# Soft-MoE down-projection from split fp32 operands, with the first layer two experts ahead

### What is the reference?

```python
logits = jnp.einsum('bnd,esd->bnes', xn, sn)
dispatch = jax.nn.softmax(logits, axis=1)
combine = jax.nn.softmax(logits.reshape(b, n, e * s), axis=-1)
slots = jnp.einsum('bnd,bnes->besd', xn, dispatch)          # b=4, n=512, d=128
h = jnp.einsum('besd,edh->besh', slots, w1) + b1[None, :, None, :]   # w1: 8 x 128 x 512
h = jax.nn.gelu(h, approximate=False)
eo = jnp.einsum('besh,ehd->besd', h, w2) + b2[None, :, None, :]      # w2: 8 x 512 x 128
out = jnp.einsum('bmd,bnm->bnd', eo.reshape(b, e * s, DIM), combine)
```

### Which lines change?

The second layer becomes three products of split operands, as the first one: high w2 with high h, remainder of w2 with high h, high w2 with remainder of h, four tiles each. ScalarE makes the high part of w2 (a ring of four), GpSimd its remainder; VectorE makes both parts of h (a ring of three), the parts of expert e+1 ahead of the bias addition of expert e. `hidden` runs two experts ahead instead of one. The token products of sequence 0 over the first three quarters of the slots move ahead of the last down-projection, and those of sequences 1 and 2 are put around the last transposes. Buffers of the token stage now share their memory with the new rings.

```diff
@@ -22,6 +22,8 @@
 HID = 4 * D
 HT = HID // P
 BS = B * S
+W2_RING = 4
+H_RING = 3
 
 LN_EPS = 1e-5
 RMS_EPS = 1e-5
@@ -144,14 +133,39 @@
         bound_row = CT[0:B, B - 1, 1, :]
         cap = CT[0:B, B - 1, 2, :]
         count = CT[0:B, B - 1, 3, :]
-        slots_sb = sb("slots_sb", [P, ET, D])
-        slotsT = sb("slotsT", [P, E, S])
         slotsT_hi = sb("slotsT_hi", [P, E, B, S], F32R)
         slotsT_lo = sb("slotsT_lo", [P, E, B, S], F32R)
         w1_sb = sb("w1_sb", [P, E, HID])
         w1_hi = sb("w1_hi", [P, E, HID], F32R)
         w1_lo = sb("w1_lo", [P, E, HID], F32R)
         w2_sb = sb("w2_sb", [P, E, HT, D])
+        eo = sb("eo", [P, ET, B, D])
+
+        with ExitStack() as tokens_only:
+
+            def tok(name, shape, dt=F32):
+                return tokens_only.enter_context(nc.sbuf_tensor(name, shape, dt))
+
+            snT = tok("snT", [P, ES])
+            snT_hi = tok("snT_hi", [P, ES], F32R)
+            snT_lo = tok("snT_lo", [P, ES], F32R)
+            z1 = tok("z1", [P, NT, D])
+            hT = tok("hT", [P, NT, P])
+            z = tok("z", [P, NT, D])
+            zT_hi = tok("zT_hi", [P, NT, P], F32R)
+            zT_lo = tok("zT_lo", [P, NT, P], F32R)
+            logits0 = tok("logits0", [P, ES])
+            cmax = tok("cmax", [P, ES])
+            nm_rows = tok("nm_rows", [P, ES])
+            Dn = tok("Dn", [P, NT, ES])
+            onehot = tok("onehot", [PL + 1, N])
+            slotsT = tok("slotsT", [P, E, S])
+            slots_sb = tok("slots_sb", [P, ET, D])
+
+        w2_hi = sb("w2_hi", [P, W2_RING, HT, D], F32R)
+        w2_lo = sb("w2_lo", [P, W2_RING, HT, D], F32R)
+        h_hi = sb("h_hi", [P, H_RING, HT, BS], F32R)
+        h_lo = sb("h_lo", [P, H_RING, HT, BS], F32R)
 
         h = C[:].rearrange("p t q -> p (t q)").rearrange("p (u j q) -> p u j q", u=2, j=HT)
 
@@ -429,6 +445,13 @@
             split_w1(B - 2)
             split_slotsT(B - 2)
             split_w1(B - 1)
+
+            for e in range(E):
+                pool.wait_ge(w2_hi_ready, e + 1)
+                if e >= W2_RING:
+                    pool.wait_ge(eoT_done, e - W2_RING + 1)
+                nc.gpsimd.tensor_tensor(w2_lo[:, e % W2_RING, :, :], w2_sb[:, e, :, :], w2_hi[:, e % W2_RING, :, :].bitcast(F32),
+                                        ALU.subtract).then_inc(w2_lo_ready, 1)
 
 
         @block.scalar
@@ -579,14 +602,24 @@
             turn(B - 1, 0)
 
 
+            def round_w2(e):
+                if e >= W2_RING:
+                    act.wait_ge(eoT_done, e - W2_RING + 1)
+                nc.scalar.activation(w2_hi[:, e % W2_RING, :, :], w2_sb[:, e, :, :], ACT.Copy).then_inc(w2_hi_ready, 1)
+
             for e in range(E):
                 if e >= 2:
-                    act.wait_ge(eoT_done, e - 1)
+                    act.wait_ge(h_lo_ready, e - 1)
                 for j in range(HT):
                     k = e * HT + j
                     act.wait_ge(h_done, k // 2 + 1)
                     nc.scalar.activation(h[:, e % 2, j, :], pL[(k // 2) % 4][:, (k % 2) * BS:(k % 2 + 1) * BS],
                                          ACT.Gelu, bias=cols[:, k:k + 1]).then_inc(gelu_done, 1)
+                if e == 0:
+                    round_w2(0)
+                    round_w2(1)
+                if e < E - 2:
+                    round_w2(e + 2)
 
 
         @block.vector
@@ -846,7 +879,19 @@
                 dve.wait_ge(eo_done, i + 1)
                 nc.vector.tensor_copy(eo[:, i, :, :], pT[i % 2][:].rearrange("p (b d) -> p b d", b=B)).then_inc(eo_ready, 1)
 
+            def split_h(e):
+                dve.wait_ge(gelu_done, HT * (e + 1))
+                if e >= H_RING:
+                    dve.wait_ge(eoT_done, e - H_RING + 1)
+                nc.vector.tensor_copy(h_hi[:, e % H_RING, :, :], h[:, e % 2, :, :]).then_inc(h_hi_ready, 1)
+                dve.wait_ge(h_hi_ready, e + 1)
+                nc.vector.tensor_tensor(h_lo[:, e % H_RING, :, :], h[:, e % 2, :, :], h_hi[:, e % H_RING, :, :].bitcast(F32),
+                                        ALU.subtract).then_inc(h_lo_ready, 1)
+
+            split_h(0)
             for e in range(E):
+                if e + 1 < E:
+                    split_h(e + 1)
                 if e >= 3 and e % 2:
                     out_eo((e - 3) // 2)
                 dve.wait_ge(eoT_done, e + 1)
@@ -1092,13 +1137,24 @@
                         last.then_inc(h_done, 1)
 
             def down(e):
-                pe.wait_ge(gelu_done, HT * (e + 1))
                 bank = pM if e % 2 == 0 else pR
+                r, u = e % W2_RING, e % H_RING
+
+                def product(n):
+                    a, c = ((w2_hi, h_hi), (w2_lo, h_hi), (w2_hi, h_lo))[n]
+                    for j in range(HT):
+                        last = mm(bank[:, 0:BS], a[:, r, j, :], c[:, u, j, :], start=(n == 0 and j == 0), stop=(n == 2 and j == HT - 1))
+                    return last
+
+                pe.wait_ge(h_hi_ready, e + 1)
                 if e >= 2:
                     pe.wait_ge(eoT_ready, e - 1)
-                for j in range(HT):
-                    last = mm(bank[:, 0:BS], w2_sb[:, e, j, :], h[:, e % 2, j, :], start=(j == 0), stop=(j == HT - 1))
-                last.then_inc(eoT_done, 1)
+                pe.wait_ge(w2_hi_ready, e + 1)
+                product(0)
+                pe.wait_ge(w2_lo_ready, e + 1)
+                product(1)
+                pe.wait_ge(h_lo_ready, e + 1)
+                product(2).then_inc(eoT_done, 1)
 
             def tr_eo(i):
                 pe.wait_ge(eoT_ready, 2 * i + 2)
@@ -1108,15 +1164,6 @@
                     last = nc.tensor.transpose(pT[i % 2][:, b * P:(b + 1) * P], eoT[:, b, i * P:(i + 1) * P], ident)
                 last.then_inc(eo_done, 1)
 
-            pe.wait_ge(slotsT_hi_ready, B)
-            hidden(0)
-            pe.wait_ge(t_out, EARLIER_USES)
-            for e in range(E):
-                if e + 1 < E:
-                    hidden(e + 1)
-                if e >= 2 and e % 2 == 0:
-                    tr_eo(e // 2 - 1)
-                down(e)
             def y_part(b, tiles):
 
                 for i in tiles:
@@ -1126,16 +1173,28 @@
                                   start=(i == 0 and t == 0), stop=(i == ET - 1 and t == NT - 1))
                 return last
 
+            pe.wait_ge(slotsT_hi_ready, B)
+            hidden(0)
+            hidden(1)
+            pe.wait_ge(t_out, EARLIER_USES)
+            for e in range(E):
+                if e + 2 < E:
+                    hidden(e + 2)
+                if e >= 2 and e % 2 == 0:
+                    tr_eo(e // 2 - 1)
+                if e == E - 1:
+
+                    pe.wait_ge(gelu_done, HT * (E - 1))
+                    y_part(0, range(ET - 1))
+                down(e)
 
             pe.wait_ge(gelu_done, E * HT)
-            y_part(0, range(ET - 1))
+            y_part(1, range(ET - 1))
             tr_eo(ET - 1)
-            y_part(1, range(ET - 1))
+            y_part(2, range(ET - 1))
             y_part(0, [ET - 1]).then_inc(y_done, 1)
             y_part(1, [ET - 1]).then_inc(y_done, 1)
-            for b in range(2, B - 1):
-                y_part(b, range(ET)).then_inc(y_done, 1)
-
+            y_part(2, [ET - 1]).then_inc(y_done, 1)
             for t in range(NT):
                 for i in range(ET):
                     last = mm(last_banks[t][:, 0:D], CT[:, B - 1, i, t * P:(t + 1) * P], eo[:, i, B - 1, :], start=(i == 0), stop=(i == ET - 1))
```

More of the change, by code:

```diff
@@ L94, in flamingo_kernel @@
         slot_ss = sb("slot_ss", [P, ET])
-        snT = sb("snT", [P, ES])
-        snT_hi = sb("snT_hi", [P, ES], F32R)
-        snT_lo = sb("snT_lo", [P, ES], F32R)
         ctx_sq = sb("ctx_sq", [PL, DG])
@@ L107, in flamingo_kernel @@
         ones_bf = sb("ones_bf", [B, PL + 1], BF16)
-        onehot = sb("onehot", [PL + 1, N])
         warm = sb("warm", [P, N], BF16)
@@ L123, in flamingo_kernel @@
         rms = sb("rms", [P, B + ET])
-        z1 = sb("z1", [P, NT, D])
-        hT = sb("hT", [P, NT, P])
-        z = sb("z", [P, NT, D])
         zs = sb("zs", [P, B, NT, D + 1])
[L128 to L131, removed]
         nmD = sb("nmD", [P, ET])
-        nm_rows = sb("nm_rows", [P, ES])
         nmC = sb("nmC", [P, NT])
@@ L138, in flamingo_kernel @@
         scC = sb("scC", [P, B, NT])
-        Dn = sb("Dn", [P, NT, ES])
         C = sb("C", [P, NT, ES])
@@ L163, in flamingo_kernel @@
         eoT = zs[:].rearrange("p b t d -> p (b t d)")[:, 0:B * ES].rearrange("p (b q) -> p b q", b=B)
-        eo = sb("eo", [P, ET, B, D])
         eo_flat = eo[:].rearrange("p j b d -> p (j b d)")
@@ L256, in flamingo_kernel @@
         gelu_done = sem("gelu_done")
+        w2_hi_ready = sem("w2_hi_ready")
+        w2_lo_ready = sem("w2_lo_ready")
+        h_hi_ready = sem("h_hi_ready")
+        h_lo_ready = sem("h_lo_ready")
         eoT_done = sem("eoT_done")
```

### Where does the old version spend its time?

How to read it: one execution, slowest core, us unless ns; L and a number is a source line. 1 busy time by engine, 2 the same in 40 slices (tenths; PEclk the granted TensorE clock), 3 DMA queues, 4 the chain that set the end, 5 groups by cost and what they waited for, 6 DMA issues and landing times.

```text
span 131.0 us, 2158 instructions
## 1 busy us (share of the span) xinstructions
PE 115.1 (88%) x724; PEld 96.7 (74%) x726; DVE 78.1 (60%) x223; ACT 68.3 (52%) x156; POOL 44.2 (34%) x53
## 2 busy tenths in 40 slices
PE   0297999983799997999898979999999999999992
PEld 0144837952579895789766966969999999999991
DVE  0894988899795798789969477060113131422451
ACT  2299117037529708995499879968444444000000
POOL 3434383047853368935824423340000000000000
PEclk9999999999856999999999999999999999999999
DMA  3999994000000000000000000000000000000422
GB/s 119 285 368 332 331 332 123 0 0 5 0 0 3 0 0 0 0 0 0 3 5 0 0 3 0 0 5 0 0 0 0 5 0 0 0 0 5 160 80 80
DMA packets 7912, 7.34 MB, mean 56 GB/s; under 512 B 551, under 2 KB 5855, under 8 KB 7903
## 3 DMA queue, kind: packets, MB, share of 16 engines
q1 hardware_dynamic: 7488, 6.91, 16.8%
q10 hardware_dynamic: 415, 0.32, 0.8%
HBM read 6.18 MB, written 1.05 MB: 55 GB/s over the span
## 4 chain that ended last, share of the span: by engine, by line
PE 72%; DVE 14%; DMA 4%; ACT 3%; issue 3%; POOL 2%; ACTq 0%; DVEq 0%
PE pL L1071 9%; PE pM L1011 9%; PE pL L1125 8%; PE pL L927 8%; PE pT L892 7%; PE pM L1100 5%; PE pR L1100 5%; PE pM L913 4%; DMA eo<-in_ctx 4%; PE pR L1011 3%; DVE nmC L726 2%; PE pM L919 2%; DVE nmD L739 2%; PE pR L980 2%; PE pR L974 2%
## 5 line engine op out<-in xcount | busy, mean ns | idle before, releaser
L588 ACT ACTIVATE C<-pL,cols 128x256 f32<-128x256 f32 x32 | 12.4, 478 | 10.8 <-PE pL L1071 10.8
L405 POOL TENSOR_TENSOR w_lo<-w_sb,w_hi 128x512 fp32r<-128x512 f32 x8 | 10.1, 1274 | 14.2 <-ACT w_hi L518 14.2
L457 ACT ACTIVATE CT<-pT 128x512 f32<-128x512 f32 (+1 forms) x16 | 9.0, 598 | 9.8 <-PE pT L892 9.8
L1011 PE MATMUL pM<-zs,Dn 128*128 (+1 forms) x96 | 13.6, 278 | 0.0
L1011 PEld LDWEIGHTS pM<-zs,Dn 128*128 128x128 f32 x96 | 12.1, 191 | 1.1 <-issue 1.0
L726 DVE TENSOR_REDUCE nmC<-pL 128x1 f32<-128x512 f32 x16 | 10.9, 682 | 2.7 <-PE pL L927 2.5
L468 ACT ACTIVATE C<-pL,nmC 128x512 f32<-128x512 f32 x16 | 11.0, 694 | 1.9 <-DVE cmax L734 1.9
L892 PE MATMUL pT<-cst,C 128*128 128x128 f32 x64 | 9.8, 293 | 1.6 <-ACT C L468 1.6
L1125 PE MATMUL pL<-eo,CT 128*128 128x128 f32 x96 | 11.0, 275 | 0.0
L1125 PEld LDWEIGHTS pL<-eo,CT 128*128 128x128 f32 x96 | 11.0, 192 | 0.1
L1071 PE MATMUL pL<-slotsT_hi,w_hi 128*128 128x256 f32 x32 | 10.2, 322 | 0.0
(11 more groups left out here) (145 smaller groups left out, 266.2 us busy)
## 6 DMA issues: line engine op xcount, KB each, us to landing
w_sb<-in_L_ffn_w SPq DMA_DIRECT2D x16, 256.0 KB, 6.3
x_sb<-in_x SPq DMA_DIRECT2D x4, 256.0 KB, 5.1
out_y<-x_sb SPq DMA_DIRECT2D x3, 256.0 KB, 2.0
eo<-in_ctx ACTq DMA_DIRECT2D x1, 308.0 KB
cst<-in_small SPq DMA_DIRECT2D x1, 281.0 KB, 3.4
Dn<-in_L_ffn_slot_embeds SPq DMA_DIRECT2D x1, 256.0 KB, 5.0
out_y<-x_sb SPq DMA_DIRECT2D x2, 128.0 KB, 1.7
W_sb<-in_L_xattn_W_in SPq DMA_DIRECT2D x1, 64.0 KB, 4.8
```

Of the source, the lines that this page charges most:

```text
L405: nc.gpsimd.tensor_tensor(w1_lo[:, 2 * b + k, :], w1_sb[:, 2 * b + k, :], w1_hi[:, 2 * b + k, :].bitcast(F32), ALU.subtract).then_inc(w_lo ...
L588: nc.scalar.activation(h[:, e % 2, j, :], pL[(k // 2) % 4][:, (k % 2) * BS:(k % 2 + 1) * BS], ACT.Gelu, bias=cols[:, k:k + 1]).then_inc(ge ...
L1011: last = mm(dst, Dn[:, t, j * P:(j + 1) * P], zs[:, b, t, :], start=(t == 0 and j in (0, ET - 1)), stop=(t == NT - 1 and j >= ET - 2))
```

### What were the times without the change?

| | us |
|---|---|
| median of 3 runs | 131.36 |
| lowest and highest | 129.91, 131.46 |
| span of the profiled execution | 131.0 |
| TensorE busy in that span | 115.1 (88%) |
| ScalarE GELU, 32 of 128x256 | 12.4, 478 ns each |
| GpSimd w1 remainders, 8 of 128x512 | 10.1, 1274 ns each |
| TensorE eoT transposes of one pair, in the chain of waits | 0.44 |
| TensorE token products of the last stage, 96 records of 128x128 | 11.0, 275 ns each |

### What did the forecast say?

It took TensorE's own work to bound the expert stage, with VectorE now level: 2.4 us saved, most lost to waits on VectorE, ending between 0.8 us earlier and 1.4 us later; the middle gave 131.2 us, range 129.3 to 133.2.

### Faster or slower?

Slower: a run takes 3.3% more time than it did.

The kernel takes 135.24 us (median of 4 runs, 134.53 to 135.6) against 131.19 us before: ratio 1.0329, 95% interval 1.027 to 1.0388, slower by about 4 us. The profiled execution took 135.22 us with a span of 133.4 us.

A forecast was written before the change was run, and what follows sets the result against it.

The forecast's parts named there:

- TensorE's saving: Expert stage, second layer: twelve split products at 1.43 us replace eight fp32 passes at 1.73; 0.30 us less per expert, 2.4 over eight.
- lost to waits for VectorE: Expert stage: most of the 2.4 us saving goes to waits on VectorE, which works in order and is now level with TensorE.
- Walking the queues: Last down-projection and three token tiles: end about 0.8 us earlier with a 0.75 us rounding, 1.4 us later with 1.2.
- cheap rounding: VectorE's rounding of h (128x1024): 0.75 us if like the 478 ns SBUF operation, otherwise up to 1.2; forecast leaned to 0.75.
- The three roundings on ScalarE: Between first and second expert's GELU: 0.59 us each, making the second expert's h ready about 1.8 us later.
- the first layer of the fourth expert: Expert stage, TensorE: forecast to wait too, because ScalarE's roundings make h of the second expert about 1.8 us later.
- the price of VectorE's work: Expert stage: rounding, subtraction, bias addition and half an eo copy, 2.8 to 3.3 us per expert against TensorE's 3.08.
- GpSimd's subtractions as a hazard: Slower case: slow copy and GpSimd's 1.27 us subtractions push VectorE to 3.5 us or more per expert, 134.2 us; chance 0.13.

### Why was the prediction wrong?

It forecast 131.2 us, 129.3 to 133.2, with at most a small change; measured were 135.24 us against 131.19 before.

The main cause: GpSimd and VectorE hold each other up. The change gives GpSimd eight subtractions (remainders of w2) and VectorE a rounding and a subtraction per expert, all on operands in SBUF and most of it at the same time. Each engine's split operations wait while one of the other runs: VectorE's 128x1024 subtraction takes 1.23 us alone and up to 2.20 us beside GpSimd, its rounding 0.68 us alone and up to 1.68 us, GpSimd's 128x512 subtraction 1.27 us alone and up to 2.28 us. Over the eight experts VectorE loses 6.7 us (13.7 - 8 x 1.23, and 8.3 - 8 x 0.69). With GpSimd's eight subtractions left out the stage from the last slots to the last residual took 42.35 us; with them 47.78 us, and 47.84 us when they ran but nobody read what they made. So 5.4 us of this stage come from them. Without them the change would have been a small gain: the stage took 1.06 us less than the 43.41 us before, and the kernel 129.13 us, ratio 0.9832 (0.9678 to 0.9987).

By the starts on TensorE, with these subtractions against without, the 5.4 us lie almost all in the first three experts. The second-layer products of the first two take 2.10 and 2.51 us instead of 1.44, as they wait for the remainder of h. From the first layer that precedes the first transposes to the next first layer 7.09 us pass instead of 3.77: a wait for VectorE's bias addition and, behind it, TensorE's clock at half. The rest of the stage adds 0.4 us.

The Trainium skill, SBUF — State Buffer, section "Who interferes with whom", says that VectorE and GpSimd share one pair of SBUF ports under an exclusive lock: a VectorE cast in its fast two-port mode, or a VectorE operation with two SBUF inputs beside a GpSimd operation that reads SBUF, excludes the other for the whole instruction, while one with at most one SBUF input outside that mode does not. The trace agrees: the second GpSimd operation (1.27 us alone) ends 1.16 us behind the end of VectorE's subtraction, and VectorE's bias addition, which reads PSUM, stays at 0.47 us beside a busy GpSimd. The rounding is held up too; alone it takes 0.69 us for 1024 elements per partition, about as long as the copy of eo from PSUM for 512 (0.68 us).

Point by point:

- TensorE's saving (twelve split products at 1.43 us instead of eight fp32 passes at 1.73 us, 2.4 us in all) was right in size: the three blocks of four products take 0.48 us each where they run without a wait, 1.44 us. From one expert's first layer to the next 3.16 us passed before, and 2.88 us with GpSimd's subtractions left out: 0.28 us less per expert, 2.2 us over eight.
- That much of this saving would be lost to waits for VectorE was right as a mechanism. Walking the queues with a cheap rounding of 0.75 us gave a gain of 0.8 us; the rounding took 0.69 us, and with GpSimd out of the way the stage took 1.06 us less than before. That the two numbers are close is partly luck. Of the 1.2 us lost there, about 0.4 us lie ahead of the first transposes, where VectorE's new work delays the bias addition; 0.7 us lie ahead of the third, and the same wait appears with the second layer in fp32 and no new work on VectorE. It comes from the deeper run-ahead, which the prediction put at nothing.
- The three roundings on ScalarE between the first two experts' GELU were priced nearly right: the h of the second expert is complete 1.6 us later than before, counted from the start of the stage (7.63 against 6.07 us; forecast 1.8). But the first layer of the fourth expert, which was to wait for it, did not: it follows directly on the product before it.
- The failing step is the price of VectorE's work: 2.8 to 3.3 us per expert, from operations that ran alone. Alone they do add up to 2.7 us (1.23, 0.69 and 0.47 us and half of a 0.68 us copy); beside GpSimd it was 3.6 us on average (22.0 us of splits over eight experts, and the same rest) and nearly 4 us at first: the bias additions of the first two experts start at 94.66 and 98.58 us, 3.92 us apart. The prediction named GpSimd's subtractions as a hazard (3.5 us or more per expert, 134.2 us) but gave slower a chance of 0.13. It even took the fact that they run beside VectorE for a reason to lean to the cheap rounding, where it was the reason against it. Six of the eight ran back to back from 88.36 to 99.77 us, while VectorE made the splits of the first four experts.
- Two costs behind the wait were missing. TensorE stood still for 2.14 us ahead of the first transposes and its clock fell to 0.50 (1.2 GHz) for over 3 us; with dummy products in that wait the clock stayed up and 1.22 us of the stage came back. The transposes stood ahead of the down-projection while they waited for a bias addition at the end of VectorE's queue; with the transposes behind it 2.56 us came back, which includes the clock.
- The deeper run-ahead and the new order alone, with the second layer in plain fp32, gave ratio 1.0056 (0.9994 to 1.0117) and 0.78 us more in the stage. Nearly all of it is the third transposes' wait for the bias addition of the down-projection right ahead of them (0.74 us by the starts). The ratio alone does not tell this from nothing.

### What carries over to other kernels?

Before giving GpSimd elementwise work on SBUF, look at what VectorE does in the same microseconds: two idle slots that overlap are not two free engines, and each operation can cost nearly the sum of both (2.20 us for 1.23 and 1.27 here). A wait that is harmless at one place in an in-order queue is dear at another: let the operation that depends on the slowest engine stand behind those that are ready. Price an operation from a row in which the other engine was as busy as it will be.

### What did the hardware show beyond expectation?

- The turns are strict enough to be read off: of VectorE's eight subtractions in the full change four took 1.22 or 1.23 us and four 2.18 to 2.20 us, with nothing between, and the slow ones are those that GpSimd was ahead of. The roundings show values between (0.68 to 1.68 us), by how much of GpSimd's operation was left.
- A rounding from fp32 to fp32r in SBUF took 0.68 us on 128x1024 elements, a subtraction of the same size with two SBUF inputs 1.23 us, with GpSimd idle.
- The granted clock fell to 0.50 behind a stop of 2.14 us, with two shorter waits ahead of it (0.35 and 0.81 us by the timeline), and was back at 1.00 in the stretch of 103 to 104 us.
